# Eight-wide attention heads: scores and their maxima in two halves of two PSUM banks each

## The diff under test

In the stages with heads of width 8 (`dense`), `scores` writes banks 0 and 1 once the first half of the exponential has read them, signals, and then writes banks 2 and 3 behind the second half and signals again. `maxima` reduces each half as it comes, and signals once, behind the second. The matmuls of a half alternate between two strips of the array instead of four. The other two stages of this kind keep the one piece.

```diff
     elif p["kind"] == "heads":
         per = len(items_of(p))
-        n.update(proj_ps=per, proj_ev=per, s_ps=2, s_max=2, ...
+        n.update(proj_ps=per, proj_ev=per, s_ps=4 if p["dense"] else 2, s_max=2, ...
...
             def scores(n):
 
                 projected(per * (n // 2) + p["ready"])
-                eng.wait_ge(sem["p_exp"], after["p_exp"](0, 2 * n))
                 masked = p["mask"] in ("causal", "window")
-                if masked:
-                    for g in range(4):
-                        eng.matmul(b.s[:, g, :, :], const_bf("ident"), bcast(const_bf(p["mask"]), 1, 4),
-                                   start=True, stop=False)
-                for s in range(4):
-                    for g in range(4):
-                        q, k = pair(n, g, s)
-                        ins = eng.matmul(b.s[:, g, s, :], q, k, start=not masked, stop=not masked or s == 3)
-                ins.then_inc(sem["s_ps"], 1)
+                pieces = 2 if p["dense"] else 1
+                for piece in range(pieces):
+                    gs = range(4 // pieces * piece, 4 // pieces * (piece + 1))
+                    eng.wait_ge(sem["p_exp"], after["p_exp"](0, max(2 * n - pieces + piece + 1, 0)))
+                    if masked:
+                        for g in gs:
+                            eng.matmul(b.s[:, g, :, :], const_bf("ident"), bcast(const_bf(p["mask"]), 1, 4),
+                                       start=True, stop=False)
+                    for s in range(4):
+                        for g in gs:
+                            q, k = pair(n, g, s)
+                            ins = eng.matmul(b.s[:, g, s, :], q, k, start=not masked, stop=not masked or s == 3)
+                    ins.then_inc(sem["s_ps"], 1)
...
             def maxima(n):
-                eng.wait_ge(sem["s_ps"], after["s_ps"](0, n + 1))
                 if n >= 2:
                     eng.wait_ge(sem["mx_ps"], after["mx_ps"](0, n - 1))
-                eng.tensor_reduce(b.max[:, n % 2, :].rearrange("p (g s) -> p g s", g=4)[:, :, 0:4],
-                                  b.s[:, :, :, :], AX_X, ALU.max).then_inc(sem["s_max"], 1)
+                pieces = 2 if p["dense"] else 1
+                for piece in range(pieces):
+                    gs = slice(4 // pieces * piece, 4 // pieces * (piece + 1))
+                    eng.wait_ge(sem["s_ps"], after["s_ps"](0, pieces * n + piece + 1))
+                    ins = eng.tensor_reduce(b.max[:, n % 2, :].rearrange("p (g s) -> p g s", g=4)[:, gs, 0:4],
+                                            b.s[:, gs, :, :], AX_X, ALU.max)
+                ins.then_inc(sem["s_max"], 1)
```

More of the change, by code:

```diff
@@ L265, in signal_counts @@
         per = len(items_of(p))
-        n.update(proj_ps=per, proj_ev=per, s_ps=2, s_max=2, mx_ps=2, mx_ev=2, st_ps=2, p_exp=4, pv_ps=2,
+        n.update(proj_ps=per, proj_ev=per, s_ps=4 if p["dense"] else 2, s_max=2, mx_ps=2, mx_ev=2, st_ps=2, p_exp=4, pv_ps=2,
                  p_rec=2 if p["dense"] else 4, o_norm=2, o_ps=1, cleared=1 / 16)
```

## What the kernel has to compute

```python
# L0_attn, for each of the 32 sequences
q, k, v = split(x @ W_qkv)                        # 16 heads of width 8
scores = einsum("bhsd,bhtd->bhst", q, k) * 8 ** -0.5
scores = scores + window_mask                     # (j <= i) & (j > i - 32)
out = softmax(scores) @ v ... @ W_out
# L1_attn: the same on a layer-normed x, with biases and a causal mask
```

## Baseline

| what | value |
|---|---|
| time, median of 3 runs | 3815.61 us (3809.4 to 3816.37) |
| the profiled execution's own time | 3832.15 us |
| span of the profiled execution | 3830.4 us |
| busy share of the span: PE, DVE, ACT, POOL | 79%, 59%, 39%, 33% |
| mean granted TensorE clock | 0.887 of full speed |
| DVE L1511 (`maxima`), 128 in four stages of this kind of which two are changed | 289.6 us busy, 2262 ns each, 299.3 us idle before them, released by PE L1292 |
| ACT L1488 (the exponential), 256 in these four stages | 248.1 us busy, 1021 ns each, 182.6 us idle before them, released by PE L1310 |

### One profiled run, no edit

One profiled execution on the slowest core, in us unless ns is written; L12 is line 12 of the kernel. 1 busy time (PEld: TensorE's weight loads), 2 busy tenths in 40 slices (PEclk: granted clock), 3 DMA queues, 4 the chain that ended last, 5 costly groups with the idle time before them and its releaser, 6 DMA issues. The chain is left out here.

```text
span 3830.4 us, 88468 instructions
## 1 busy us (share of the span) xinstructions
PE 3014.1 (79%) x33512; PEld 2300.8 (60%) x33512; DVE 2254.2 (59%) x6293; ACT 1476.4 (39%) x2818; POOL 1252.2 (33%) x1353
## 2 busy tenths in 40 slices
PE   6886998789977986887788875975999759566592
PEld 5665776567755764665566654753676548444471
DVE  3555777668756454454477775345667454465544
ACT  2332443344432432343355541533666215212141
POOL 3553222100013353222133336234333143510535
PEclk9998999899989998999799996987999659787596
DMA  6000000000000230000100001220000113200132
GB/s 239 3 3 9 2 2 9 6 12 6 5 33 23 86 83 21 2 3 24 52 11 9 10 17 54 73 62 15 2 1 1 42 36 95 71 7 32 44 108 71
DMA packets 135417, 132.47 MB, mean 35 GB/s; under 512 B 25729, under 2 KB 113793, under 8 KB 134017
## 3 DMA queue, kind: packets, MB, share of 16 engines
q1 hardware_dynamic: 118656, 93.60, 7.7%
q0 software_dynamic: 16384, 33.59, 3.0%
HBM read 69.44 MB, written 57.67 MB: 33 GB/s over the span
## 5 line engine op out<-in xcount | busy, mean ns | idle before, releaser
L1511 DVE TENSOR_REDUCE arena<-banks 128x16 f32<-128x2048 f32 x128 | 289.6, 2262 | 299.3 <-PE banks L1292 299.3
L1145 POOL DMA_INDIRECT arena<-yd,arena x256 | 246.3, 962 | 323.1 <-DMA yd<-arena 249.1
L1996 POOL TENSOR_TENSOR arena<-arena 128x1024 f32<-128x1024 f32 x128 | 242.5, 1901 | 274.8 <-DVE arena L1960 274.8
L692 PE MATMUL banks<-weights,arena 128*128 x1120 | 329.6, 412 | 0.8
L1488 ACT ACTIVATE arena<-banks 128x1024 f32<-128x1024 f32 x256 | 248.1, 1021 | 182.6 <-PE banks L1310 182.6
L1521 DVE RECIPROCAL arena<-banks 128x256 f32<-128x256 f32 x128 | 223.5, 1749 | 130.0 <-PE banks L1351 68.9
L2242 POOL TENSOR_TENSOR t_var_eps<-t_meanvar,eps 128x4 f32<-128x4 f32 (+1 forms) x144 | 28.5, 198 | 799.3 <-DVE t_meanvar L2233 799.1
L802 ACT ACTIVATE arena<-banks 128x256 f32<-128x256 f32 (+2 forms) x320 | 124.3, 388 | 359.1 <-PE banks L692 359.1
L2119 POOL TENSOR_TENSOR var_eps<-meanvar,eps 128x4 f32<-128x4 f32 (+1 forms) x80 | 15.8, 197 | 702.2 <-DVE meanvar L2097 682.1
L1012 DVE TENSOR_TENSOR arena<-arena,banks 128x176 f32<-128x176 f32 (+2 forms) x240 | 102.4, 427 | 225.7 <-ACT arena L802 221.4
L713 PE MATMUL banks<-weights,arena 128*128 (+2 forms) x1440 | 218.8, 280 | 2.3 <-ACT arena L814 1.7
(11 more groups left out here) (280 smaller groups left out, 7230.9 us busy)
## 6 DMA issues: line engine op xcount, KB each, us to landing
arena<-xd SPq DMA_DIRECT2D x320, 64.0 KB
yd<-arena SPq DMA_DIRECT2D x160, 128.0 KB
xd<-zeros SPq DMA_DIRECT2D x4, 4352.0 KB, 28.7
weights<-in_w_L_ffn SPq DMA_DIRECT2D x1, 4372.5 KB, 12.9
arena<-yd,arena POOLq DMA_INDIRECT x256, 2.5
weights<-in_w_L_ffn SPq DMA_DIRECT2D x1, 3076.0 KB, 11.2
xd<-x_state,arena POOLq DMA_INDIRECT x192, 2.2
weights<-in_w_L_ffn SPq DMA_DIRECT2D x1, 2980.5 KB, 10.8
```

The costliest lines, as they stand in the source:

```text
L692: ins = eng.matmul(dst, b.xt[:, k % 2, :], w[:, bass.ds(at + n * inner, inner)], start=True, stop=True)
L1145: eng.indirect_dma_start(b.g[:, at % G_RING, k, :], None, yd[0:(i // GROUPS + 1) * HALF * P, :], bass.IndirectOffsetOnAxis(b.slot_y[:, n:n ...
L1511: eng.tensor_reduce(b.max[:, n % 2, :].rearrange("p (g s) -> p g s", g=4)[:, :, 0:4], b.s[:, :, :, :], AX_X, ALU.max).then_inc(sem["s_max" ...
L1996: eng.tensor_tensor(probs, probs, bcast(b.rec[:, n % 2, hs], 2, P), ALU.mult)\
```

## On the chip

The kernel now needs 0.55% more time.

The changed kernel takes 3841.11 us (median of 13 runs, 3834.25 to 3850.57) against 3819.57 us for the kernel before on the same chips: a ratio of 1.0055, 95% interval 1.004 to 1.007. It is slower by 15 to 27 us, where 22 us less had been forecast. The profiled execution took 3839.34 us, with a span of 3837.6 us.

What follows compares the result with a forecast made beforehand. The order of waits in each turn's closed chain, no engine being full, was taken to bound both stages. Plain turns gain about 25 us, projection turns lose 3, so 22 us are saved: 3794 us, range 3765 to 3813.

Steps and rivals of the forecast that it cites:

- The turn is one closed chain of waits and no engine is full: Both stages, 64 turns in all: the order of waits bounds a turn of about 9.0 us; no engine is full.
- The early start is worth 0.4 us: TensorE's masks start after the exponential's first half: the gap up to 155.47 and a little drain go, 0.4 us.
- Half a set of scores on two strips of the array takes as long as a whole one on four: Scores on TensorE: a half has 16 records but two strips, eight on each as before, so 0.9 us per half.
- Mask and scores of the two halves take 2.74 us instead of 1.85, 0.89 more: TensorE: 1.37 us per half, so the last scores come about 0.45 us later, after the earlier start.
- A plain turn gains 0.7 to 0.85 us: Turns without projection: 1.15 us of maxima overlapped, less 0.45 for later scores, plus a rounding; 32 turns give about 25 us.
- Projection turns gain 0.1 us in the first changed stage and lose 0.3 in the second: Every other turn follows TensorE's later scores, not the earlier maxima; their 32 turns sum to a loss of 3 us.
- The stated way to the slow side: Halves cost over 0.9 us each, projection turns lose 0.9, plain turns gain 0.3: 19 us more, 3835 us; slower 0.06.

## Afterwards

### Why the prediction was wrong

**The main cause.** A turn makes the attention of one of the 32 sequences. In every second turn, called a projection turn here, a key and query projection stands behind the scores; the others are called plain. The halves made TensorE's masks and scores 1.21 us longer in each turn (3.26 instead of 2.05 us). In the projection turns this lateness went down ScalarE's queue: the projection on TensorE, its five copies on ScalarE, and only then the copy of the maxima, for which the transposed scores wait. These turns grew from 9.02 to 9.47 us in the first changed stage and from 9.07 to 9.92 us in the second, where TensorE now idles 0.85 us for the copied maxima and the profile before shows no such wait. The other turns shrank only from 9.02 to 8.79. A pair of turns is thus 0.22 us longer in the first stage and 0.62 us in the second, 16 x 0.84 = 13 us in all. With the starts and ends of the stages the two traces show 15.4 us more: the first changed stage, taken together with the unchanged one behind it, went from 653.76 to 658.89 us (about 1 us of this in the unchanged one), and the other changed stage from 314.15 to 324.44. With nothing changed but ScalarE's order, the maxima ahead of the projection's copies, the same halves took 3810.42 us against 3815.41 for the kernel before, ratio 0.9975, with 17.58 and 17.59 us for a pair.

**The turn is one closed chain of waits and no engine is full: right.** The lengths after follow from that chain. In the plain turn: 0.34 us from the earlier start, 1.06 us from the shorter last reduction (1.23 instead of 2.29 us), less 1.21 us on TensorE, gives a gain of 0.19; measured 0.23.

**The early start is worth 0.4 us: right in size.** It gave 0.34 us; the masks start 1.75 us behind the start of the exponential instead of 2.09.

**Half a set of scores on two strips of the array takes as long as a whole one on four: right.** The trace after has 1.09 us for a half and 1.10 for the whole before, each counted to the start of the next full-height instruction. In both, a strip starts eight records, most of them 0.11 us apart. With only the order of strips changed, two and then the other two, in one piece with the masks in front, the scores took 1.65 us instead of 1.10 and the kernel became slower by 0.9%.

**Mask and scores of the two halves take 2.74 us instead of 1.85, 0.89 more: wrong, and this is the step that failed.** They take 3.26 instead of 2.05, 1.21 more. I had counted 0.9 us for a set of scores, the stretch in which its records start, and half of the masks' 0.95 us for each half. Two things were missing, and both are paid once in a turn before and twice after. From the last score record to the start of the next full-height instruction pass another 0.20 us. From the last mask to the first score pass 0.31 us, while masks follow one another at 0.22, so two masks take 0.54 us and not 0.48. That makes 0.20 + 0.12 = 0.32 us, the whole difference between 0.89 and 1.21. With all masks ahead of the two halves, the same matmuls took 2.60 us, because the second pair of strips then started before the first was done. The Trainium skill, in "TensorEngine Tiling (Array Packing)", section "Key Properties", says that a change of tiling mode drains TensorE. The traces agree: the masks start 0.20 us behind the last score record of the first half, where records on a strip follow one another at 0.11 us.

**A plain turn gains 0.7 to 0.85 us: mis-sized, it gained 0.23.** Of the 0.55 us that are missing from the 0.78 behind the forecast 25 us, 0.32 are the step above and 0.06 the early start. Another 0.09 are the reduction: half of it takes 1.23 us and not half of 2.29, so that 1.06 us are gained and not 1.15. The rest had been added as a rounding, for which there was no reason.

**Projection turns gain 0.1 us in the first changed stage and lose 0.3 in the second: right mechanism, mis-sized by the same term.** They follow TensorE's scores and not the maxima, as foreseen. But the scores end 0.87 us later against the exponential, not 0.45. Where ScalarE's copies had no slack (second stage) the turn lost 0.85 us, and where they had some, 0.45. The loss of 3 us forecast for these turns became 16 x (0.45 + 0.85) = 21 us, and the gain of 25 us forecast for the plain ones became 32 x 0.23 = 7 us. The stated way to the slow side, halves dearer than counted so that projection turns lose 0.9 us and plain turns gain 0.3, is what happened in kind, though the first stage lost only half of that; a slower kernel had been given a chance of 0.06.

**What stays open.** The median rose by 21.5 us, interval 15 to 27, and the traces place 15.4 us in the changed stages and the one behind the first, at its lower edge. The rest of the two traces cannot settle the remainder, since an untouched stage differs by as much. One cross-attention stage took 111.5 us in the trace before and 97.6 in the one after, and its twin 105.1 and 112.8. The stretches of the two, first of before and then of after (length, busy times, granted clock of TensorE, DMA share, GB/s):

```profile
2992.00:3104.00 112.00, 84.42 (x285) 57.24 (x286) 57.82 (x193) 27.93 (x39) 8.44 (x14) 0.62 0.09 33
3466.00:3571.00 105.00, 75.36 (x284) 50.52 (x284) 57.35 (x190) 27.76 (x39) 8.44 (x14) 0.68 0.07 25
```

```profile
3006.00:3104.00 98.00, 66.76 (x285) 44.39 (x286) 57.55 (x192) 27.97 (x39) 8.45 (x14) 0.78 0.10 38
3466.00:3579.00 113.00, 86.59 (x286) 59.59 (x287) 58.22 (x194) 27.68 (x38) 8.44 (x14) 0.61 0.06 21
```

The longer one always has the lower granted clock, in both directions, so single traces differ here by up to 14 us in stages whose code is the same. Whether the change also lowers the granted clock on average, and loses time by it outside its own stages, was not tested. In the session with all masks first, the mean clock over the whole kernel was 0.890 in its ten runs and 0.893 in the thirteen of the kernel before; with the maxima copied first it was 0.892 against 0.894, and the kernel gained less than its turns did. Halves that keep all four strips busy (two heads of each strip in each half) were not tried: with the present placing of heads in banks each half would touch all four banks, and the scores of one half would be written into banks that the exponential of the other still reads.

### What to carry to other kernels

Splitting a packed set of matmuls along the axis by which it is packed halved the work of each part here and kept its time: before dividing, see which strips each part uses, and count the stretch to the next instruction's start, with every change between strip-wise and full-height matmuls. When a producer becomes later, follow every in-order queue behind it, as the turn with a second customer (here the projection's copies ahead of the maxima) can pay in full what the other turn hides. A change that loses by such a queue may win once the queue is reordered, and the reordering alone may gain nothing: here both together gave a ratio of 0.9975, the halves alone 1.0055 and the reordering alone 1.0012.

### What the runs showed of the hardware beyond what was expected

- The records of score matmuls on one strip of the array start 0.11 us apart, the second of a set 0.21 us behind the first (eight from 156.42 to 157.32 in the kernel before), whether two strips work or four. The next full-height instruction starts 0.20 us behind the last of them. The count to it is 1.10 us for 32 records on four strips and 1.09 for 16 on two.
- Two pairs of strips one after the other overlap if no full-height matmul stands between them: the second pair started 0.56 us behind the first, at 148.37, with the first pair's last record at 148.70, and both took 1.65 us. With masks between, the second started 1.63 us behind the first.
- In the first turn of the first stage of the changed kernel the same instructions took about twice their later time, 1.78 us for the weight loads of a half instead of 0.97, while the granted clock is given as 1.00 from 20 to 38 us. The change, with two such halves ahead of the first exponential, reached it 3.1 us later than the kernel before (36.4 against 33.3 us), whose first scores had the usual 0.98 us. There the weight loads of the transposed scores took 1.73 and 1.86 us from 29.5 us on, and the granted clock is given as 0.81 from 26 to 32 us and 0.78 from 32 to 38. What slows the first scores of the changed kernel is not shown.

```profile
25.75 1.78 PEld L1295 LDWEIGHTS banks<-arena 32*128 32x128 f32 x16 [0.84 <-issue]
...
28.72 1.78 PEld L1295 LDWEIGHTS banks<-arena 32*128 32x128 f32 x16 [0.84 <-issue]
```
